# A two-pass-product descent kernel on one core: loops placed by empty instructions, every slab loaded in every pass, the gradient's turn moved to the second buffer

## The chip, the cores and the metric

The kernel runs on one core of a Trainium2 chip. The metric is the device time of one execution in microseconds (us). Three runs of the kernel before took 4542.61, 4548.84 and 4573.32 us.

## The reference

The reference normalizes an image batch by groups, makes a start value from a 3x3 convolution, and then takes five steps of gradient descent with a large matrix W_exp (8192 rows, 10368 columns, float32):

```python
y = relu(conv(x, Wff, P)); flat_y = pad(y).reshape(B, -1)      # 32 x 10368
def step(fy, _):
    r = flat_x - fy @ W_exp.T                                  # 32 x 8192
    e = sqrt(sum(r * r))
    grad = -(r / e) @ W_exp                                    # 32 x 10368
    return (fy - LR * grad, e)
flat_y, _ = scan(step, flat_y, None, length=5)
return inner(flat_y) + conv(x, Wbyp, 0)
```

The result is added to x. Each of the five steps (the kernel calls them passes) uses all of W_exp twice: once for the residual r and once for the gradient.

## The kernel before, in words

W_exp does not fit on the chip. Its rows are cut into 42 slabs of 192 rows, and 128 rows that stay on the chip for the whole run (the kept part). A slab comes in five pieces by columns: four of 1536 KB and a last one of 1632 KB. There are two slab buffers, `slab[0]` and `slab[1]`.

A pass has 43 steps (`STEPS`), numbered 0 to 42: one for each slab and one, step 2, for the kept part. In a step two products run on TensorE, woven into each other by `step` (line 578). Product 1 (`product1`, line 510) is the product of the current f with this step's slab. It needs the slab transposed, which VectorE does ahead of it in ten chunks (`turn`, line 383) into four slots of the buffer `wT`. Product 2 (`product2` and `product2_last`, lines 548 and 563) multiplies the residual of the step before with the slab of the step before, and sums the gradient in six PSUM banks (`g_bank`). So a slab is used for product 1 in one step and for product 2 in the next. At the end of a step ScalarE copies y (line 327), TensorE folds it (line 537), and VectorE turns the residual (`turn_s`, line 414).

Loads are issued by SyncE (`load_slab`, line 232). A buffer's first four pieces are issued when product 2 has used them (`main_done`), which is after the third of ten chunks of a step; its last piece when `last_done` says so. ScalarE loads the rows of x for a step (`load_x`, line 279).

In the kernel before, the last two slabs of a pass stay in their buffers and are the first two of the next pass, so the order of the slabs turns by 40 from pass to pass, and a pass after the first loads 40 slabs: 202 loads in all.

Between two passes (`pass_end`, VectorE line 426, TensorE line 597) the kernel does the last product 2; sums the energy (line 436); TensorE spreads the sum (line 603), ScalarE takes its root (line 349), VectorE inverts and scales it; VectorE transposes the six banks of the gradient (lines 444 and 447) into `gT` and `gT_last`; TensorE moves their blocks back into PSUM (lines 609 and 617); and VectorE adds the gradient to f bank by bank (`step_f`, line 451). Product 1 of the next pass's first step (`first_step`, line 591) needs f bank by bank (`f_ready`) and its slab's turned chunks (`t_ready`). `gT` and `gT_last` lie in slots 2 and 3 of `wT`. So chunks 0 and 1 of the next pass are turned before the end of the pass, and chunks 2 and 3 only after the moves, between the first and the second f update.

On every engine the steps 4 to 41 of a pass are a hardware loop (`Fori`) of two steps, and all else is written out; each of the five passes has its own copy of the code. On TensorE the program's list has 28,757 instructions of 64 bytes. A loop body has 1,658 instructions, the first loop begins at instruction 2935 of the list, and each loop begins 5,691 after the one before.

Of the kernel before, what the change touches and what calls it, by code (L numbers as in the profile page):

```python
# [11 lines left out]
PASSES, LR = 5, 0.01  # L12
# [7 lines left out]
QUADS = 4  # L20
Q = P // QUADS
BANK = 512
# [4 lines left out]
XS = 6  # L27
# [6 lines left out]
BUFS = 2  # L34

STEPS = SLABS + 1
KEPT_STEP = 2
LOADS = SLABS // BUFS - 1
assert SLABS % 2 == 0 and KEPT_XS % 2 == 0


# [8 lines left out]
SLOTS_END = (4 * CHUNK + 2) * ROWS  # L50
HALVES = [288, 256]
assert sum(HALVES) == WIDTHS[4]

CONV_IMAGES = BANK // HW
CONV_ROUNDS = B // (CONV_IMAGES * QUADS)
# [7 lines left out]
def build(nc, x_in, wff_in, wbyp_in, w_pieces, w_last, w_kept, w_kept_last, out):  # L63
# [4 lines left out]
    with ExitStack() as ctx:  # L68
# [45 lines left out]
        ident = wT[:, SLOTS_END - P:SLOTS_END]  # L114


        gT = wT[:, SLOT_AT[2]:SLOT_AT[2] + QUADS * BANK]
        gT_last = wT[:, SLOT_AT[2] + QUADS * BANK:SLOT_AT[2] + QUADS * BANK + 2 * HALVES[0]]


        end_room = slab[0]
# [89 lines left out]
        @block.sync  # L211
        def _(sp):
            def load_piece(s, b, n):
                source = w_last[s] if n == PIECES - 1 else w_pieces[s, n]
                nc.sync.dma_start(piece_of(b, n), source).then_inc(landed[b][n], 16)  # L215

            sp.dma_start(x_in_rows, x_in.rearrange("b (g c) h w -> (b g) (c h w)", g=GN_GROUPS)
                         .rearrange("(t p) c -> p t c", p=P)).then_inc(x_loaded, 16)
            for n in range(PIECES):
                load_piece(0, 0, n)  # L220

            sp.wait_ge(f_ready, 6)
            sp.wait_ge(xn_stored, 16)
            sp.wait_ge(res_stored, 16 * QUADS)
            sp.wait_ge(f0_stored, 16 * QUADS * CONV_ROUNDS)
            for n in range(PIECES):
                load_piece(1, 1, n)
            for n in range(PIECES):
                source = w_kept_last if n == PIECES - 1 else w_kept[n]
                sp.dma_start(piece_of(None, n), source).then_inc(kept_landed[n], 16)  # L230

            def load_slab(s, b, used):

                sp.wait_ge(main_done, used)
                for n in range(PIECES - 1):
                    load_piece(s, b, n)
                sp.wait_ge(last_done, used)
                load_piece(s, b, PIECES - 1)

            for p in range(PASSES):  # L240
                for b in range(BUFS):
                    load_slab((p * (SLABS - BUFS) + BUFS + b) % SLABS, b, p * STEPS + b + 1)
                with sp.Fori(1, LOADS) as i:
                    for b in range(BUFS):
                        load_slab((i * BUFS + (p * (SLABS - BUFS) + BUFS + b)) % SLABS, b,
                                  i * BUFS + (p * STEPS + BUFS + b))

            sp.wait_ge(main_done, PASSES * STEPS - 1)
            sp.wait_ge(last_done, PASSES * STEPS - 1)
            for q in range(QUADS):  # L250
                sp.dma_start(res_end[q * Q:(q + 1) * Q], res_quarters[q]).then_inc(res_back, 16)
            sp.wait_ge(summed, 1)
            for q in range(QUADS):
                sp.dma_start(out_quarters[q], result[q * Q:(q + 1) * Q]).then_inc(out_stored, 16)
            sp.wait_ge(out_stored, 16 * QUADS)
# [22 lines left out]
        def _(act):  # L278
# [53 lines left out]
                                     accum_out=energy[:, bass.ds(at, 1)]).then_inc(squared, 1)  # L332

            for p in range(PASSES):
                first = p * (SLABS - BUFS)
                S = p * STEPS
                step(0, S, 0, 0, (first + 2) % SLABS)
                step(1, S + 1, 1, 1, (first + 3) % SLABS)
                step(2, S + 2, 0, None)
                step(3, S + 3, 1, 0, (first + 4) % SLABS)  # L340
                with act.Fori(0, SLABS // 2 - 3) as i:
                    for j in range(2):
                        step(i * 2 + (4 + j), i * 2 + (S + 4 + j), j, 1 - j,
                             (i * 2 + (first + 5 + j)) % SLABS)
                step(SLABS - 2, S + SLABS - 2, 0, 1, (first + SLABS - 1) % SLABS)
                step(SLABS - 1, S + SLABS - 1, 1, 0)
                step(SLABS, S + SLABS, 0, 1)
                act.wait_ge(e_total, p + 1)
                nc.scalar.activation(e_col[:, 1:2], e_sum_at, ACT.Sqrt).then_inc(e_root, 1)  # L349

        @block.vector
        def _(dve):
# [73 lines left out]
            def pass_end(p):  # L426
                last, final = p * STEPS + SLABS, p == PASSES - 1
                used = (last + 1) * CHUNKS - 1
                loads = loads_before(p + 1, 0)
                if not final:  # L430
                    turn(last + 1, 0, 0, 0, loads, used)
                turn_s(last, 1, 0)
                if not final:
                    turn(last + 1, 1, 0, 0, loads, used + 1)
                dve.wait_ge(squared, last + 1)
                nc.vector.tensor_reduce(e_col[:, 0:1], energy[:, :], AXIS_X, ALU.add).then_inc(e_sum, 1)
                dve.wait_ge(e_root, p + 1)
                nc.vector.reciprocal(e_col[:, 2:3], e_col[:, 1:2]).then_inc(e_step, 1)  # L438
                dve.wait_ge(e_step, p * 2 + 1)
                nc.vector.tensor_scalar(e_col[:, 3:4], e_col[:, 2:3], -LR, None, ALU.mult).then_inc(e_step, 1)  # L440

                dve.wait_ge(main_done, last + 1)
                for q in range(QUADS):
                    nc.vector.transpose(gT[:, q * BANK:(q + 1) * BANK], g_bank[q][:, :]).then_inc(g_turned, 1)  # L444
                dve.wait_ge(last_done, last + 1)
                for h in range(2):
                    nc.vector.transpose(gT_last[:, h * HALVES[0]:(h + 1) * HALVES[0]],
                                        g_bank[4 + h][:, 0:HALVES[0]]).then_inc(g_turned, 1)
                dve.wait_ge(e_step, p * 2 + 2)

                def step_f(n):
                    dve.wait_ge(g_moved, p * 2 + (2 if n >= 4 else 1))
                    at, cols = (STARTS[4] + (n - 4) * HALVES[0], HALVES[n - 4]) if n >= 4 else (STARTS[n], BANK)
                    here = fT[:, at:at + cols]
                    nc.vector.scalar_tensor_tensor(here, g_bank[n][:, 0:cols], e_col[:, 3:4], here,  # L455
                                                   ALU.mult, ALU.add).then_inc(f_ready, 1)

                step_f(0)

                dve.wait_ge(g_moved, p * 2 + 2)  # L460
                for n in range(1, 6):
                    if not final:
                        for half in range(2 if n < PIECES else 0):
                            turn(last + 1, 2 * n + half, 0, 0, loads, False if n == 1 else None)
                    step_f(n)

            for p in range(PASSES):
                S = p * STEPS
                if p == 0:
                    for n in range(SLOTS, CHUNKS):  # L470
                        turn(0, n, 0, 0, 1)
                step(S + 1, 1, 1, loads_before(p, 0), 0)
                step(S + 2, None, 0, 1, 1)
                step(S + 3, 0, 1, loads_before(p, 1), None)
                with dve.Fori(1, SLABS // 2 - 1) as i:
                    for j in range(2):
                        step(i * 2 + (S + 2 + j), 1 - j, j, i + (loads_before(p, 0) + j), j)
                step(S + SLABS, 1, 0, loads_before(p, LOADS), 0)
                pass_end(p)

            dve.wait_ge(f_ready, (PASSES + 1) * 6)
# [8 lines left out]
        def _(pe):  # L490
# [106 lines left out]
            def pass_end(p):  # L597
                last = p * STEPS + SLABS
                pe.wait_ge(s_ready, last + 1)
                product2(1, range(XS), False, final=True)  # L600
                product2_last(1, range(XS // 2), False)
                pe.wait_ge(e_sum, p + 1)
                nc.tensor.matmul(e_sum_at, quarter_ones[:, :], e_col[:, 0:1], start=True, stop=True).then_inc(e_total, 1)
                product2_last(1, range(XS // 2, XS), False, final=True)

                pe.wait_ge(g_turned, p * 6 + 4)
                for q in range(QUADS):
# [17 lines left out]
            pe.wait_ge(x_zeroed, 2)  # L625
            for p in range(PASSES):
                S = p * STEPS
                first_step(p)
                step(S + 1, 1, 1, 0, loads_before(p, 0), first=True)
                step(S + 2, None, 0, 1)  # L630
                step(S + 3, 0, 1, None, loads_before(p, 1))
                with pe.Fori(1, SLABS // 2 - 1) as i:
                    for j in range(2):
                        step(i * 2 + (S + 2 + j), 1 - j, j, j, i + (loads_before(p, 0) + j))
                step(S + SLABS, 1, 0, 0, loads_before(p, LOADS))
                pass_end(p)


# [32 lines left out]
```

## Time and profile before

| what | us |
|---|---|
| median of three runs | 4548.84 |
| the profiled execution's own time | 4557.88 |
| its span, from the first to the last instruction | 4556.1 |
| TensorE matmuls busy | 4168.4 (91%) |
| VectorE busy | 3820.3 (84%) |
| ScalarE busy | 207.4 (5%) |
| DMA traffic | 1634.93 MB, mean 359 GB/s |
| packets of the instruction queue q8 | 238, 3.90 MB |

The profile is of one execution. Busy time is summed over the whole span; matmuls are pipelined, so a busy TensorE is not one at its peak. The granted clock is the share of full speed that TensorE was given. A row of the windows view has the stretch, its length, the busy time and count of instructions of TensorE's matmuls, its weight loads, VectorE, ScalarE and GpSimd in this order, the granted clock, the DMA share and the rate. The stretches here are cut at starts of the copies of y (line 327).

### The profile page before, as it was taken

The page shows a single profiled execution, that of the slowest core. Times are in us where ns is not written, and L with a number is a line of the kernel's source. Part 1 is how long each engine was busy: PE and PEld are TensorE (multiplying, and loading weights), DVE is VectorE, ACT ScalarE, POOL GpSimd, SP SyncE. Part 2 cuts the span into 40 slices and gives each one's busy share as a digit, 9 for nine tenths or more (in the row PEclk, how much of TensorE's full clock was granted, in tenths as well). Part 3 has the DMA queues.
Part 4 walks back from the last instruction along what each step waited for, and adds up shares of the span by engine and source line. Part 5 has one row for each costly group of instructions (what it writes and reads, how often), then busy time and mean ns, then how long its engine had stood idle before and what let it go on. Part 6 is the DMA issues. An engine that isn't in the chain of part 4 may idle for free.

```text
span 4556.1 us, 187783 instructions
## 1 busy us (share of the span) xinstructions
PE 4168.4 (91%) x87698; PEld 2160.7 (47%) x87698; DVE 3820.3 (84%) x2473; ACT 207.4 (5%) x656; POOL 6.6 (0%) x14
## 2 busy tenths in 40 slices
PE   4999998988888889989999998999999989999998
PEld 2454544444434444444455554444555544455554
DVE  5898888878777678888889888888889978899997
ACT  0000000000000000000000000000000000000000
POOL 0000000000000000000000000000000000000000
PEclk9999999999999999999999999999999999999999
DMA  8899998858778788839999995799999948999997
GB/s 294 362 410 378 403 374 366 366 217 336 323 319 353 318 364 357 368 147 397 391 406 413 410 411 237 323 393 400 401 410 410 411 201 353 400 409 411 410 411 292
DMA packets 164520, 1634.93 MB, mean 359 GB/s; under 512 B 20304, under 2 KB 32944, under 8 KB 33968
## 3 DMA queue, kind: packets, MB, share of 16 engines
q1 hardware_dynamic: 147072, 1616.97, 86.3%
q10 hardware_dynamic: 17200, 13.98, 1.3%
q8 instruction: 238, 3.90, 0.3%
q14 instruction: 10, 0.08, 0.0%
HBM read 1626.40 MB, written 4.47 MB: 358 GB/s over the span
## 4 chain that ended last, share of the span: by engine, by line
PE 79%; DMA 10%; DVE 5%; issue 4%; ACT 1%; SPq 0%; POOL 0%; DVEq 0%; ACTq 0%; POOLq 0%
PE bank L557 33%; PE bank L522 31%; PE bank L571 11%; DMA slab<-w_pieces 9%; DVE wT L398 4%; PE bank L544 3%; ACT y_sb L327 1%; DMA slab<-w_last 1%; DVE fT L455 0%; DVE wT L444 0%; PE bank L499 0%; PE bank L534 0%; SPq L215 0%; DVE sT L418 0%; DMA slab<-f_scratch 0%
## 5 line engine op out<-in xcount | busy, mean ns | idle before, releaser
L398 DVE STREAM_TRANSPOSE wT<-slab 128x1536 f32<-128x1536 f32 (+1 forms) x2150 | 3658.4, 1753 | 409.6 <-PE bank L522 214.2
L522 PE MATMUL bank<-wT,fT 128*32 128x192 f32 (+1 forms) x34830 | 1823.0, 331 | 176.3 <-issue 65.6
L522 PEld LDWEIGHTS bank<-wT,fT 128*32 128x32 f32 x34830 | 1060.6, 110 | 1230.1 <-DVE wT L398 504.3
L557 PE MATMUL bank<-slab,sT 32*32 32x512 f32 x40960 | 1561.5, 606 | 39.2 <-issue 35.4
L557 PEld LDWEIGHTS bank<-slab,sT 32*32 32x32 f32 x40960 | 536.7, 103 | 680.9 <-issue 615.7
L571 PE MATMUL bank<-slab,sT 64*64 64x256 f32 (+1 forms) x10240 | 717.5, 398 | 3.0 <-issue 2.9
L571 PEld LDWEIGHTS bank<-slab,sT 64*64 64x64 f32 x10240 | 417.6, 132 | 216.1 <-issue 138.1
L418 DVE STREAM_TRANSPOSE sT<-bank 128x384 f32<-128x384 f32 (+1 forms) x215 | 123.0, 572 | 229.8 <-PE bank L544 229.4
L544 PE MATMUL bank<-y_sb,fold_to 128*128 128x192 f32 (+1 forms) x860 | 196.3, 351 | 98.5 <-ACT y_sb L327 98.5
L327 ACT ACTIVATE y_sb<-bank 128x192 f32<-128x192 f32 (+1 forms) x215 | 70.7, 329 | 3843.4 <-PE bank L534 3843.4
L544 PEld LDWEIGHTS bank<-y_sb,fold_to 128*128 128x128 f32 x860 | 133.3, 189 | 179.2 <-ACT y_sb L327 179.2
L331 ACT ACTIVATE squares<-sT 128x384 f32<-128x384 f32 (+1 forms) x215 | 111.9, 520 | 388.7 <-DVE sT L418 388.7
L534 PE MATMUL bank<-x_rows,minus_fold 128*32 128x192 f32 x420 | 103.3, 328 | 0.0
L499 PE MATMUL bank<-slab,y_sb 128*32 128x512 f32 x96 | 12.1, 663 | 48.6 <-POOL slab L275 48.6
L534 PEld LDWEIGHTS bank<-x_rows,minus_fold 128*32 128x32 f32 x420 | 46.5, 111 | 0.1
L331 ACT ACTIVATION_READ_ACCUMULATOR squares<-sT (+1 forms) x215 | 40.1, 187 | 0.0
L438 DVE RECIPROCAL e_col<-e_col 128x1 f32<-128x1 f32 x5 | 0.8, 164 | 36.1 <-ACT e_col L349 36.1
L405 DVE TENSOR_TENSOR slab<-bank,slab 128x512 f32<-128x512 f32 x4 | 2.8, 692 | 33.1 <-PE bank L506 33.0
L499 PEld LDWEIGHTS bank<-slab,y_sb 128*32 128x32 f32 x96 | 3.4, 121 | 56.4 <-issue 56.4
L455 DVE SCALAR_TENSOR_TENSOR fT<-bank,e_col,fT 128x512 f32<-128x512 f32 (+2 forms) x30 | 18.5, 642 | 3.6 <-PE bank L609 3.6
L444 DVE STREAM_TRANSPOSE wT<-bank 128x512 f32<-128x512 f32 x20 | 12.5, 682 | 0.0
L609 PE MATMUL bank<-wT,fold 32*32 32x512 f32 x160 | 5.8, 600 | 7.3 <-DVE wT L444 7.3
(48 smaller groups left out, 59.0 us busy)
## 6 DMA issues: line engine op xcount, KB each, us to landing
slab<-w_pieces SPq DMA_DIRECT2D x808, 1536.0 KB, 12.8
slab<-w_last SPq DMA_DIRECT2D x202, 1632.0 KB, 15.7
x_rows<-xn_scratch ACTq DMA_DIRECT2D x202, 24.0 KB, 5.5
slab<-w_kept SPq DMA_DIRECT2D x4, 1024.0 KB, 25.8
slab<-xn_scratch ACTq DMA_DIRECT2D x3, 1024.0 KB, 12.5
f_scratch<-slab ACTq DMA_DIRECT2D x16, 81.0 KB, 1.9
slab<-f_scratch ACTq DMA_DIRECT2D x4, 324.0 KB, 5.5
slab<-w_kept_last SPq DMA_DIRECT2D x1, 1088.0 KB, 30.8
```

Source lines behind the costliest of these rows:

```text
L327: nc.scalar.activation(y_sb[:, 0:xs * Q], y_bank[parity][:, 0:xs * Q], ACT.Copy).then_inc(y_copied, 1)
L331: nc.scalar.activation(squares[:, 0:xs * 2 * B], sT[:, 0:xs * 2 * B], ACT.Square, accum_out=energy[:, bass.ds(at, 1)]).then_inc(squared, 1)
L398: nc.vector.transpose(to, of).then_inc(t_ready, 1)
L418: nc.vector.transpose(sT[:, 0:cols], y_bank[parity][:, 0:cols]).then_inc(s_ready, 1)
L444: nc.vector.transpose(gT[:, q * BANK:(q + 1) * BANK], g_bank[q][:, :]).then_inc(g_turned, 1)
L455: nc.vector.scalar_tensor_tensor(here, g_bank[n][:, 0:cols], e_col[:, 3:4], here, ALU.mult, ALU.add).then_inc(f_ready, 1)
L499: last = nc.tensor.matmul(banks[r][k * C:(k + 1) * C, :], wff[:, kh, :], x_shift[:, b0:b0 + CONV_IMAGES, kh * H:kh * H + HW], start=(kh == ...
L522: done = nc.tensor.matmul(y[k * B:(k + 1) * B], fT[:, block * B:(block + 1) * B], turned[:, i * rows:(i + 1) * rows], start=(block < QUADS ...
L534: nc.tensor.matmul(y[k * B:(k + 1) * B], minus_fold[:, :], x[:, 0:rows], start=False, stop=True).then_inc(y_done, 1)
L544: last = nc.tensor.matmul(to[:, half], fold_to[:, half].rearrange("p q b -> p (q b)"), y_sb[:, 0:xs * Q], start=True, stop=True)
L557: last = nc.tensor.matmul(g_bank[q][n * B:(n + 1) * B, :], sT[rows, at:at + B], piece_of(b, n)[rows, x * BANK:(x + 1) * BANK], start=first ...
L571: last = nc.tensor.matmul(g_bank[4 + pair][2 * h * B:2 * (h + 1) * B, 0:HALVES[h]], sT[rows, 2 * x * B:2 * (x + 1) * B], piece_of(b, 4)[ro ...
```

## The change

- A pass begins with slab 0 and loads all 42 slabs: `LOADS` is 21, slab 0 and slab 1 of the next pass are loaded at the end of a pass, and there are 210 loads. The x rows follow the same order.
- `gT` and `gT_last` lie in the fourth piece of `slab[1]`. The load of that piece at a pass's end waits for the moves (`g_moved`).
- VectorE turns chunks 2 and 3 of the next pass before the gradient's transposes; these no longer stand behind the root of the energy; the first two f updates follow each other.
- TensorE spreads the energy's sum before the last part of product 2, not in its middle.
- TensorE executes `2 * FILL[p]` waits for a semaphore that has been raised long before, ahead of each pass.

```diff
-LOADS = SLABS // BUFS - 1
+LOADS = SLABS // BUFS
...
+FILL = [122, 0, 138, 0, 138]
...
-        gT = wT[:, SLOT_AT[2]:SLOT_AT[2] + QUADS * BANK]
-        gT_last = wT[:, SLOT_AT[2] + QUADS * BANK:SLOT_AT[2] + QUADS * BANK + 2 * HALVES[0]]
+        at_piece = slab[1][:, XS * STARTS[3]:XS * STARTS[4]]
+        gT = at_piece[:, 0:QUADS * BANK]
+        gT_last = at_piece[:, QUADS * BANK:QUADS * BANK + 2 * HALVES[0]]
...
-            def load_slab(s, b, used):
+            def load_slab(s, b, used, moved=None):
                 sp.wait_ge(main_done, used)
                 for n in range(PIECES - 1):
+                    if n == 3 and moved is not None:
+                        sp.wait_ge(g_moved, moved)
                     load_piece(s, b, n)
                 sp.wait_ge(last_done, used)
                 load_piece(s, b, PIECES - 1)
             for p in range(PASSES):
+                if p > 0:
+                    load_slab(0, 0, p * STEPS - 1)
+                    load_slab(1, 1, p * STEPS, moved=p * 2)
                 for b in range(BUFS):
-                    load_slab((p * (SLABS - BUFS) + BUFS + b) % SLABS, b, p * STEPS + b + 1)
-                with sp.Fori(1, LOADS) as i:
+                    load_slab(BUFS + b, b, p * STEPS + b + 1)
+                with sp.Fori(1, LOADS - 1) as i:
...
+            for b in range(BUFS):
+                act.wait_ge(x_landed[b], 16 * (PASSES * LOADS + 1))
...
                 nc.vector.tensor_reduce(e_col[:, 0:1], energy[:, :], AXIS_X, ALU.add).then_inc(e_sum, 1)
+                if not final:
+                    for n in range(2, SLOTS):
+                        turn(last + 1, n, 0, 0, loads, False)
+
+                dve.wait_ge(main_done, last + 1)
+                for q in range(QUADS):
+                    nc.vector.transpose(gT[:, q * BANK:(q + 1) * BANK], g_bank[q][:, :]).then_inc(g_turned, 1)
                 dve.wait_ge(e_root, p + 1)
...
-                dve.wait_ge(main_done, last + 1)
-                for q in range(QUADS):
-                    nc.vector.transpose(gT[:, q * BANK:(q + 1) * BANK], g_bank[q][:, :]).then_inc(g_turned, 1)
                 dve.wait_ge(last_done, last + 1)
...
                 step_f(0)
-                dve.wait_ge(g_moved, p * 2 + 2)
-                for n in range(1, 6):
+                step_f(1)
+                for n in range(2, 6):
                     if not final:
                         for half in range(2 if n < PIECES else 0):
-                            turn(last + 1, 2 * n + half, 0, 0, loads, False if n == 1 else None)
+                            turn(last + 1, 2 * n + half, 0, 0, loads)
                     step_f(n)
...
                 product2(1, range(XS), False, final=True)
-                product2_last(1, range(XS // 2), False)
                 pe.wait_ge(e_sum, p + 1)
                 nc.tensor.matmul(e_sum_at, quarter_ones[:, :], e_col[:, 0:1], start=True, stop=True).then_inc(e_total, 1)
-                product2_last(1, range(XS // 2, XS), False, final=True)
+                product2_last(1, range(XS), False, final=True)
...
             for p in range(PASSES):
                 S = p * STEPS
+                for _ in range(2 * FILL[p]):
+                    pe.wait_ge(consts, 1)
                 first_step(p)
```

## Rows read from the trace of the kernel before

**Rows 1.** The page: the span, and the chain that ended last, by engine.
```profile
span 4556.1 us, 187783 instructions
...
PE 79%; DMA 10%; DVE 5%; issue 4%; ACT 1%; SPq 0%; POOL 0%; DVEq 0%; ACTq 0%; POOLq 0%
```

**Rows 2.** Windows, a loop each: stretch, us, busy (count)s, clock, DMA share, GB/s.
```profile
166.61:957.01 790.40, 740.49 (x15504) 381.08 (x15504) 668.85 (x418) 35.95 (x115) 0.00 (x0) 0.98 0.93 381
1066.41:1945.28 878.87, 770.06 (x15504) 386.54 (x15504) 674.98 (x419) 35.96 (x114) 0.00 (x0) 0.94 0.84 344
2056.53:2807.18 750.65, 722.72 (x15504) 378.31 (x15504) 669.77 (x419) 35.97 (x115) 0.00 (x0) 1.00 0.97 401
2916.13:3669.09 752.96, 723.09 (x15504) 377.99 (x15504) 668.39 (x418) 35.96 (x114) 0.00 (x0) 1.00 0.97 399
3780.60:4525.99 745.39, 723.33 (x15504) 379.00 (x15504) 666.00 (x417) 35.96 (x114) 0.00 (x0) 1.00 0.98 404
```

**Rows 3.** DMA kinds, pass 0's loop, 200 to 920: packets, MB, share of 16 engines.
```profile
q8 instruction: 36, 0.59, 0.3%
```

**Rows 4.** DMA kinds, pass 1's loop, 1100 to 1900.
```profile
q8 instruction: 90, 1.47, 0.7%
```

**Rows 5.** DMA kinds, pass 2's loop, 2090 to 2780: every queue there.
```profile
q1 hardware_dynamic: 25207, 278.83, 98.2%
q10 hardware_dynamic: 1680, 0.86, 0.4%
```

**Rows 6.** Windows: one long step; 11 steps and 24 steps of pass 2.
```profile
421.78:450.64 28.86, 21.92 (x408) 10.30 (x408) 17.97 (x11) 0.95 (x3) 0.00 (x0) 0.88 0.69 278
...
2077.11:2300.68 223.57, 208.58 (x4488) 108.55 (x4488) 196.32 (x122) 10.41 (x34) 0.00 (x0) 1.00 0.96 394
2320.13:2786.97 466.84, 455.91 (x9792) 239.57 (x9792) 420.82 (x264) 22.71 (x72) 0.00 (x0) 1.00 1.00 411
```

**Rows 7.** Timeline of the long step: start, us, what, [idle before <-releaser].
```profile
429.01 0.85 PEld L522 LDWEIGHTS bank<-wT,fT 128*32 128x32 f32 x16 [6.22 <-DVE wT L398]
```

**Rows 8.** Timeline of the boundary between passes 2 and 3.
```profile
2809.16 6.58 PE L557 MATMUL bank<-slab,sT 32*32 32x512 f32 x192 [0.68 <-DVE sT L418]
...
2817.58 1.67 PE L571 MATMUL bank<-slab,sT 64*64 64x288 f32 x24
...
2818.16 2.50 DVE L444 STREAM_TRANSPOSE wT<-bank 128x512 f32<-128x512 f32 x4
2820.58 0.80 DVE L447 STREAM_TRANSPOSE wT<-bank 128x288 f32<-128x288 f32 x2
...
2820.71 1.15 PE L609 MATMUL bank<-wT,fold 32*32 32x512 f32 x32 [1.46 <-DVE wT L444]
...
2822.11 0.75 DVE L455 SCALAR_TENSOR_TENSOR fT<-bank,e_col,fT 128x512 f32<-128x512 f32 x1 [0.72 <-PE bank L609]
2822.78 3.43 DVE L398 STREAM_TRANSPOSE wT<-slab 128x1536 f32<-128x1536 f32 x2
...
2822.92 1.51 PE L522 MATMUL bank<-wT,fT 128*32 128x192 f32 x32 [0.40 <-DVE fT L455]
...
2826.76 3.42 DVE L398 STREAM_TRANSPOSE wT<-slab 128x1536 f32<-128x1536 f32 x2
...
2826.89 2.79 PE L522 MATMUL bank<-wT,fT 128*32 128x192 f32 x32 [2.47 <-DVE fT L455]
```

**Rows 9.** Windows: from y of step 42 to y of the next step 0, two boundaries.
```profile
957.01:990.52 33.51, 21.91 (x458) 12.59 (x458) 25.23 (x27) 1.12 (x4) 0.00 (x0) 0.95 0.01 2
1945.28:1980.38 35.10, 23.78 (x458) 13.05 (x458) 25.37 (x27) 1.12 (x4) 0.00 (x0) 0.85 0.01 2
```

**Rows 10.** TensorE's semaphore instructions by line: ns min/median/max, first and last start.
```profile
L625 PEldq EVENT_SEMAPHORE  x1: 3750/3750/3750, 61.4 to 61.4; - x1
...
L593 PEldq EVENT_SEMAPHORE  x1: 51/51/51, 75.8 to 75.8; - x1
...
L512 PEldq EVENT_SEMAPHORE  x50: 51/51/51, 75.9 to 3700.8; - x50
```

More of the change, by code:

```diff
@@ L240, in _ @@
             for p in range(PASSES):
+                if p > 0:
+                    load_slab(0, 0, p * STEPS - 1)
+                    load_slab(1, 1, p * STEPS, moved=p * 2)
                 for b in range(BUFS):
-                    load_slab((p * (SLABS - BUFS) + BUFS + b) % SLABS, b, p * STEPS + b + 1)
-                with sp.Fori(1, LOADS) as i:
+                    load_slab(BUFS + b, b, p * STEPS + b + 1)
+                with sp.Fori(1, LOADS - 1) as i:
                     for b in range(BUFS):
-                        load_slab((i * BUFS + (p * (SLABS - BUFS) + BUFS + b)) % SLABS, b,
-                                  i * BUFS + (p * STEPS + BUFS + b))
+                        load_slab(i * BUFS + (BUFS + b), b, i * BUFS + (p * STEPS + BUFS + b))
             sp.wait_ge(main_done, PASSES * STEPS - 1)
@@ L334, in _ @@
             for p in range(PASSES):
-                first = p * (SLABS - BUFS)
                 S = p * STEPS
-                step(0, S, 0, 0, (first + 2) % SLABS)
-                step(1, S + 1, 1, 1, (first + 3) % SLABS)
+                step(0, S, 0, 0, 2)
+                step(1, S + 1, 1, 1, 3)
                 step(2, S + 2, 0, None)
-                step(3, S + 3, 1, 0, (first + 4) % SLABS)
-                with act.Fori(0, SLABS // 2 - 3) as i:
+                step(3, S + 3, 1, 0, 4)
+                with act.Fori(0, SLABS // 2 - 2) as i:
                     for j in range(2):
[L343 to L347, printed above, removed]
+                        step(i * 2 + (4 + j), i * 2 + (S + 4 + j), j, 1 - j, (i * 2 + (5 + j)) % SLABS)
+                step(SLABS, S + SLABS, 0, 1, 1)
                 act.wait_ge(e_total, p + 1)
                 nc.scalar.activation(e_col[:, 1:2], e_sum_at, ACT.Sqrt).then_inc(e_root, 1)
+            for b in range(BUFS):
+                act.wait_ge(x_landed[b], 16 * (PASSES * LOADS + 1))
         @block.vector
@@ L477, in _ @@
                         step(i * 2 + (S + 2 + j), 1 - j, j, i + (loads_before(p, 0) + j), j)
-                step(S + SLABS, 1, 0, loads_before(p, LOADS), 0)
+                step(S + SLABS, 1, 0, loads_before(p, LOADS - 1), 0)
                 pass_end(p)
@@ L634, in _ @@
                         step(i * 2 + (S + 2 + j), 1 - j, j, j, i + (loads_before(p, 0) + j))
-                step(S + SLABS, 1, 0, 0, loads_before(p, LOADS))
+                step(S + SLABS, 1, 0, 0, loads_before(p, LOADS - 1))
                 pass_end(p)
```

## The prediction

> **What bounds the kernel now.** I read the page first: the span, and the chain of waits by engine, which is 79% TensorE and only 10% transfers [rows 1]. That is a mean over stages, so I cut the span at the copies of y on ScalarE (line 327), which come once in a step, and asked for one window for each pass, from the copy of step 4 to that of step 42: 38 steps of the same work [rows 2]. The reader is to see five equal counts of matmuls (15504) and five different times: 790.4, 878.9, 750.7, 753.0, 745.4 us. Passes 0 and 1 are long, and in them the DMA share falls (0.93, 0.84) with the rate, so transfers do not bound them. Next I asked for the DMA kinds inside the loops. Pass 0 has 36 instruction packets, pass 1 has 90 [rows 3, 4]; pass 2 has none [rows 5], and neither have passes 3 and 4. One packet is 0.59 MB / 36 = 16.4 KB. Pass 0 has 4 steps over 27 us and pass 1 has 10 over 29 us, so nine packets go with each. Last, the step with a burst against a clean one: 28.86 us at a granted clock of 0.88 against 466.84 / 24 = 19.45 us at 1.00 [rows 6]. In it TensorE stands still for 6.22 us; the timeline names a transpose as releaser, but that chunk had been turned long before, and instruction packets arrive just then [rows 7]. So passes 0 and 1 lose time because their loop's code is loaded again now and then, and the other loops keep it.
>
> What differs is where the loops lie. The program's list has 28,757 TensorE instructions of 64 bytes, so a packet holds 256. A loop body is 1,658 of them (816 matmuls, 816 weight loads, 26 register and branch instructions), 6.48 packets, and the loops begin 5,691 apart. Counted from the start of the program, the last instruction of the loops of passes 0 to 4 lies at 240, 43, 102, 161, 220 in its block of 256. On that circle the two bad loops are neighbours (240 with 4 such bursts, 43 with 10), and the clean ones lie together from 102 to 220. If the true origin is shifted by 19 to 35 instructions, the bad bodies are just those that touch eight blocks and the clean ones touch seven.
>
> In clean stretches there is a second, smaller loss: in pass 2 the first 11 steps take 223.57 / 11 = 20.32 us with a DMA share of 0.96, the next 24 take 19.45 at 1.00 [rows 6]. In the slow ones the loads have fallen behind after the kept step, and the queue runs dry for a moment in each step.
>
> **The change, part by part.** The sum is made against the profiled execution, 4557.88 us, span 4556.1 [rows 1]; the median of the runs is 4548.84, 9 lower, about one burst.
>
> *The empty instructions' place.* Two waits make one instruction: seven waits ahead of the first matmul (lines 621 to 625, 593, 512) show as three semaphore instructions, one at each of lines 625, 593 and 512 [rows 10], the seventh riding on the weight load. So the empties are 122, 138 and 138 instructions. That moves the ends of the loops to 106, 165, 106, 165, 106. The places 106 and 165 are within four instructions of 102 and 161, where passes 2 and 3 run clean now. Hence I take all five loops as clean, at the mean of the three clean passes, (750.65 + 752.96 + 745.39) / 3 = 749.7 us [rows 2]. Pass 0: 749.7 - 790.4 = -40.7. Pass 1: 749.7 - 878.9 = -129.2. The slow first steps stay in it; what the loops would do with none of them is 38 x 19.45 = 739.1, and with all of them 38 x 20.32 = 772.2, so the bounds are -53 and +113 over five passes. I stay at the mean: the kept step that starts the lock is unchanged.
>
> The Trainium skill speaks against this part: Advanced Engine Details and Errata, section ISA Cache, says that there are only two lines of 256 instructions, and Runtime: NRT & Kernel Launch, section Instruction fetch mechanics, that a branch to a target outside that window forces a fetch; the same places also give TensorE 128 KB. By two lines every iteration would fetch all of its body wherever it lies, and the sum would lose both loop terms; rows 5 show the branch taken with no packet at all, so the measurement decides for a body that can stay.
>
> *The empty instructions' price.* No row shows a run of them. One is 51 ns long, and two in a row, at lines 593 and 512, start at 75.8 and 75.9, so about 0.1 us apart [rows 10]. I take 0.1, the nearest row in kind; the lower bound is 0.051, and below that zero, if they overlap. In pass 0 the 122 cost 12.2 us from 61.4, where the first wait begins, and end at 73.6, under the wait for the first turned f that ends at 75.8 [rows 10]: nothing, with 2 us to spare. Between passes they stand behind the moves of g and ahead of product 1, with nothing over them but the boundary's own waits.
>
> *The boundary without empties* (0 to 1 and 2 to 3), in the times of rows 8. Product 2 ends at 2809.16 + 6.58 = 2815.7. Now the transposes of g start at 2818.16, held by the root behind half of the last product. Moved ahead, they run from 2815.8 to 2818.3. TensorE does the sum's matmul and both halves of the last product until 2817.58 + 1.67 = 2819.3, the same work to the same end; the last transposes (0.80) end at 2820.1; the moves start at 2819.3 instead of 2820.71, and the first f update follows 1.4 after them as now, at 2820.7 instead of 2822.11. The two turns behind it (3.43) have already run under product 2, where VectorE waits. The second update follows at once and chunk 4 is turned when the first chunk has been used (0.81 + 0.75 after the update began), at 2822.3, or some 0.1 later for the semaphore, instead of 2826.76. Gain 4.4 each, 8.8 for two. Its cover is product 2: if piece 1 of the new slab landed more than 4 us late, it would go. In the last pass there are no turns to save: 1.4.
>
> *The boundary with empties* (1 to 2, 3 to 4). The sequencer reaches them when the last moves are issued, about 0.5 after their transposes, 2820.6; 138 x 0.1 = 13.8 later is 2834.4. The first chunk then runs at the lower clock level, 1.2 GHz, as after the idle time now (2.79 us for two chunks against 1.51 [rows 8]), 1.4 us. Chunk 4 is turned at 2835.8, 9.0 later than now; with 0.051 us it is 2.2 later, with zero 4.4 earlier. Two of them: +18.0 (bounds -8.8 and +18.0).
>
> *Eight more loads.* A slab is 4 x 1536 + 1632 KB, at 411 GB/s 19.4 us; eight are 155 us. Between y of step 42 and y of the next step 0 the DMA share is 0.01 for 33.5 to 35.1 us [rows 9]. Slab 0 is issued where every step issues its slab. Slab 1 follows when product 2 ends; its queue time ends some 33 us after the copy of y, and its last piece is turned late in step 1, over 10 us after that. SyncE's new wait before piece 3 ends at 2821.7, while pieces 0 to 2 are still queued behind slab 0; behind it stand only the rest of slab 1 and slab 2, which waits for step 1 in any case. Nothing. ScalarE's two added waits and the register changes: nothing, they are outside the chain.
>
> Sum: -40.7 - 129.2 - 8.8 + 18.0 - 1.4 = -162.1, so 4557.9 - 162.1 = **4396 us**, 3.4% below the median.
>
> **Rivals.** *The lock holds through all passes*, since eight more loads keep the queue full at each start: for it, the 1% by which clean steps are ahead of the loads; against it, passes 2 to 4, which all leave it. 4396 + 113 = 4509 at most, some 4450 to 4509 in part. *The loops are not placed* (waits already satisfied are dropped, or place is not the cause; this is also where the two-line rule leads): passes 0 and 1 as now. 4558 - 4 x 4.4 - 1.4 = 4539 if dropped, 4558 - 8.8 + 18.0 - 1.4 = 4566 if kept. Against it stand rows 5. *The loads are bare*: 4396 + 155 = 4551; against it, the idle queue of rows 9. *Slower: each wait is an instruction of its own.* Then 244, 276 and 276 empties put the ends at 228, 31, 110, 169, 248. Pass 1 stays bad (31 lies between 240 and 43), pass 4 becomes bad (248, +41), and pass 0 keeps its 41 or loses it; 276 x 0.1 costs 13.8 more at each boundary, and 244 x 0.1 passes its cover by 10. 4558 + (0 to 41) - 8.8 - 1.4 + 2 x (9.0 + 13.8) + 10 = 4603 to 4644. It decides when waits stop sharing an instruction, and rows 10 speak against it.
>
> **Numbers.** Forecast 0.84, the lock 0.06, not placed 0.05, loads bare 0.02, slower 0.03. The likeliest gives 4396. The range goes down by the cheap empties (-14, at 0.051 us 4382) and by part of the lock that goes (-20), to 4362; up by clock and pieces at the boundaries, one burst or two, and a part of the lock (+44), to 4440. Measurements of this kernel tell 1% from no change, 45 us: faster takes the forecast and most of the lock, 0.89; within it lie the rest of the lock, loops not placed and bare loads, 0.08; slower 0.03.
>
> **What would show it.** No instruction packets inside any of the five loops; 745 to 753 us for each 38 steps; boundaries of some 29 and 44 us in turn; 398 more semaphore instructions on TensorE, and their spacing; a DMA share near 0.9 in the first 33 us of a boundary. Bursts in pass 0 or 1, or new ones in 2 to 4, would make the prediction wrong; so would steps of 20.3 us to the end of a pass.

## The result, and the profile after

Four runs of the changed kernel took 4368.01 us in the median (4357.76 to 4369.15); four of the kernel before 4556.62 (4542.61 to 4573.32). The ratio is 0.958, with a 95% interval of 0.954 to 0.962: faster by 4.2%. The forecast was 4396, from 4362 to 4440. The kernel before has another median in each session below; probably the number of its bursts (nine instruction packets that one iteration loads again) varies from one execution to the next, but only one execution of it was profiled.

The profiled execution took 4367.33 us. Its page, with the span, TensorE and VectorE, the instruction queue, and the chain that ended last:

```profile
span 4365.5 us, 188278 instructions
...
PE 4114.1 (94%) x87698; PEld 2156.1 (49%) x87698; DVE 3804.7 (87%) x2473; ACT 207.4 (5%) x656; POOL 6.6 (0%) x14
...
q8 instruction: 113, 1.85, 0.2%
...
PE 90%; DVE 3%; issue 3%; DMA 2%; ACT 2%; ACTq 0%; POOL 0%; DVEq 0%; POOLq 0%; SPq 0%
```

The queue that loads code moved 113 packets instead of 238. The program's 28,757 instructions and the 398 new ones make 113.9 blocks of 256, so 113 packets are each block loaded once: no loop loaded its own again. In the chain, transfers fell from 10% to 2% [rows 1].

Windows of the changed kernel, a loop each, cut at the copies of y as in [rows 2]: stretch, us, busy (count) of matmuls, weight loads, VectorE, ScalarE, GpSimd, granted clock, DMA share, GB/s.

```profile
168.62:911.16 742.54, 723.96 (x15504) 379.10 (x15504) 666.23 (x419) 35.96 (x114) 0.00 (x0) 1.00 1.00 409
1017.94:1760.16 742.22, 723.49 (x15504) 379.52 (x15504) 665.32 (x418) 35.96 (x114) 0.00 (x0) 1.00 1.00 410
1880.98:2622.07 741.09, 723.57 (x15504) 379.57 (x15504) 665.72 (x419) 35.96 (x115) 0.00 (x0) 1.00 1.00 410
2727.12:3468.78 741.66, 723.72 (x15504) 379.49 (x15504) 665.99 (x419) 35.96 (x114) 0.00 (x0) 1.00 1.00 410
3591.82:4337.10 745.28, 723.39 (x15504) 378.51 (x15504) 666.03 (x417) 35.96 (x115) 0.00 (x0) 1.00 0.99 404
```

All five are alike, at a granted clock of 1.00. The two bad ones of [rows 2] became shorter by 47.9 and 136.7 us, and the three clean ones by 0.1 to 11.3 as well. In the loop of pass 0 no row of the instruction queue is left. The DMA kinds in it, from 200 to 880 us (packets, MB, share of 16 engines), against [rows 3]:

```profile
q1 hardware_dynamic: 25147, 278.02, 99.6%
q10 hardware_dynamic: 1680, 0.86, 0.4%
```

The four boundaries, from the copy of y of step 42 to that of the next step 0, in the same columns, against [rows 9]; the second and the fourth have 138 empties (the empty instructions that `FILL` adds):

```profile
911.16:942.40 31.24, 23.70 (x458) 12.88 (x458) 25.58 (x27) 1.12 (x4) 0.00 (x0) 0.84 0.99 414
1760.16:1805.61 45.45, 23.60 (x458) 13.47 (x458) 25.45 (x27) 1.12 (x4) 0.00 (x0) 0.81 0.67 278
2622.07:2651.81 29.74, 23.21 (x458) 12.93 (x458) 25.45 (x27) 1.11 (x4) 0.00 (x0) 0.89 1.00 419
3468.78:3516.09 47.31, 26.02 (x458) 14.31 (x458) 25.58 (x27) 1.12 (x5) 0.00 (x0) 0.78 0.66 274
```

The DMA share went from 0.01 to 0.99 and 1.00 without empties, and to 0.67 and 0.66 with them: the eight added loads fill what lay idle. The timeline of the boundary from pass 1 to 2 (start, us, engine, line, operation, [idle before, releaser]) shows what the empties cost:

```profile
1762.14 5.12 PE L566 MATMUL bank<-slab,sT 32*32 32x512 f32 x137 [0.68 <-DVE sT L425]
1763.74 3.42 DVE L405 STREAM_TRANSPOSE wT<-slab 128x1536 f32<-128x1536 f32 x2
1768.18 2.27 PE L566 MATMUL bank<-slab,sT 32*32 32x512 f32 x55 [0.92 <-issue]
1770.49 2.51 DVE L450 STREAM_TRANSPOSE slab<-bank 128x512 f32<-128x512 f32 x4 [3.32 <-PE bank L566]
1775.15 1.41 DVE L465 SCALAR_TENSOR_TENSOR fT<-bank,e_col,fT 128x512 f32<-128x512 f32 x2 [0.40 <-PE bank L617]
1790.04 5.35 PE L531 MATMUL bank<-wT,fT 128*32 128x192 f32 x64 [14.48 <-issue]
1791.67 3.44 DVE L405 STREAM_TRANSPOSE wT<-slab 128x1536 f32<-128x1536 f32 x2 [15.12 <-PE bank L531]
```

The two f updates follow each other at 1775.15, 13 us after product 2 began. Then TensorE waits for nothing that the profile shows, 14.48 us, while it goes through 138 empties: 14.48 / 138 = 0.105 each. Behind them it runs at a granted clock of 0.50, which is 1.2 GHz, up to 1795.4: 5.35 us for 64 matmuls, where 32 take 1.51 at 1.00 [rows 8]. The first row has another small stall: product 2 stops after 137 of 192 matmuls for 0.92 us, goes on 1.6 us after an instruction packet has landed (at 1766.6), and ends at 1770.45, 8.31 after its start, where it took 6.58 before [rows 8].

### The profile page after: what moved, and what is told of

It reads as the page before. It is cut to its first block, busy times and chain, and to the rows that moved or that the text cites. A ratio compares the mean times of both kernels' runs of the same rounds, so it can differ in the third digit from the quotient of the medians.

```text
span 4365.5 us, 188278 instructions
## 1 busy us (share of the span) xinstructions
PE 4114.1 (94%) x87698; PEld 2156.1 (49%) x87698; DVE 3804.7 (87%) x2473; ACT 207.4 (5%) x656; POOL 6.6 (0%) x14
## 4 chain that ended last, share of the span: by engine, by line
PE 90%; DVE 3%; issue 3%; DMA 2%; ACT 2%; ACTq 0%; POOL 0%; DVEq 0%; POOLq 0%; SPq 0%
PE bank L531 37%; PE bank L566 33%; PE bank L580 15%; PE bank L553 4%; DVE wT L405 3%; DMA slab<-w_pieces 2%; ACT y_sb L336 2%; DVE fT L465 0%; PE bank L543 0%; PE bank L508 0%; DMA slab<-f_scratch 0%; PE bank L617 0%; DVE sT L425 0%; ACTq L323 0%; DVE fT L419 0%
## 5 line engine op out<-in xcount | busy, mean ns | idle before, releaser
L566 PE MATMUL bank<-slab,sT 32*32 32x512 f32 x40960 | 1515.7, 598 | 8.3 <-issue 4.7
L450 DVE STREAM_TRANSPOSE slab<-bank 128x512 f32<-128x512 f32 x20 | 12.5, 685 | 17.3 <-PE bank L566 17.3
```

Of the source, the lines that this page charges most:

```text
L566: last = nc.tensor.matmul(g_bank[q][n * B:(n + 1) * B, :], sT[rows, at:at + B], piece_of(b, n)[rows, x * BANK:(x + 1) * BANK], start=first ...
```

## The experiments

**Without empties.** The changed kernel, all counts zero.

```diff
-FILL = [122, 0, 138, 0, 138]
+FILL = [0, 0, 0, 0, 0]
```

> The changed kernel with FILL all zero, so that the five loops lie where they lay before (ends at 240, 43, 102, 161, 220 in their blocks of 256). Theory (place decides whether a loop keeps its code): bursts of nine instruction packets come back in passes 0 and 1 alone, those 38 steps take some 790 and 880 us instead of 742, and all four boundaries take 30 to 31 us; 4367 + 48 + 137 - 15 - 17 = about 4520 us. Rival (the bursts went for another reason, such as the loads or the boundary): no bursts, 4367 - 32 = 4335 us.

It took 4499.86 us. Its windows of the loops of passes 0 to 2 (columns as above):

```profile
166.72:944.78 778.06, 732.48 (x15504) 379.31 (x15504) 670.76 (x419) 35.99 (x114) 0.00 (x0) 0.99 0.95 391
1050.97:1923.38 872.41, 771.08 (x15504) 386.93 (x15504) 673.11 (x419) 36.01 (x115) 0.00 (x0) 0.94 0.86 350
2028.27:2770.49 742.22, 723.72 (x15504) 379.21 (x15504) 665.47 (x419) 36.01 (x114) 0.00 (x0) 1.00 0.99 409
```

Passes 0 and 1 have the bursts again, 2 and 9 of them (18 and 81 instruction packets); passes 2 to 4 have none. With two bursts in pass 0 instead of four the two loops are 12 and 8 us shorter than expected, and the time is 20 us less. So the rest of the change does not cure the loops. Its four boundaries are 29.39, 29.30, 29.66 and 31.21 us.

**The empties alone.** The kernel before with `FILL` and the waits of it, and nothing else.

> The kernel before with the empty instructions and nothing else. Theory: no bursts in any loop; boundaries of 33.5 us without empties and 46 to 48 with them (14.6 us of empties behind the last moves, begun 1 us later than in the changed kernel). With 742 us for each loop the sum is 4376 us; if the slow first steps belong to the turned order of the slabs, passes 2 to 4 keep 6 to 14 us of them and it is 4390 to 4400. Rival (place alone is not enough): bursts stay in passes 0 and 1, 4570 us or more.

The median is 4383.64 us (4382.30 to 4384.35), the ratio 0.960 (0.953 to 0.968). No loop has a burst; they take 743.56, 741.48, 747.63, 741.36 and 744.66 us. The empties alone bring nearly the whole gain (the changed kernel has 0.958, and 0.960 in another session). Two boundaries, the first without and the second with empties:

```profile
910.96:944.99 34.03, 21.19 (x458) 12.20 (x458) 25.37 (x27) 1.12 (x5) 0.00 (x0) 0.98 0.01 2
1764.59:1809.97 45.38, 23.03 (x458) 13.43 (x458) 25.33 (x27) 1.11 (x5) 0.00 (x0) 0.81 0.01 2
```

Against the changed kernel, the boundary without empties is 2.8 us longer here and the one with them is the same (45.38 and 45.45): there the two turns of the old order lie beside the empties, and to move them ahead gains nothing. The order of the slabs, which still turns here, does not cost steps either.

**Other places.** The changed kernel with ends at 230, 20, 80, 92 and 250 in their blocks, to find the edges of the bad stretch.

```diff
-FILL = [122, 0, 138, 0, 138]
+FILL = [246, 243, 1, 209, 99]
```

> The changed kernel with FILL = [246, 243, 1, 209, 99], which puts the ends of the five loops at 230, 20, 80, 92 and 250 in their blocks of 256; its boundaries are long and only its loops are read. Theory (a loop loses its code when it touches eight blocks instead of seven, with an origin shifted by 19 to 35): 250 and 20 have bursts, 80 has them too, 230 and 92 lie at the edges and one shift must explain both; the bad stretch is 121 wide. Rival (bad only near the two places seen): 80 and 92 clean.

It took 5081.38 us. The five loops:

```profile
180.88:923.96 743.08, 723.20 (x15504) 379.07 (x15504) 667.40 (x419) 36.00 (x114) 0.00 (x0) 1.00 1.00 410
1055.46:1922.45 866.99, 761.98 (x15504) 383.84 (x15504) 673.46 (x419) 35.99 (x114) 0.00 (x0) 0.95 0.86 352
2027.66:3014.01 986.35, 785.69 (x15504) 390.15 (x15504) 677.09 (x419) 36.01 (x115) 0.00 (x0) 0.88 0.76 310
3143.55:4135.38 991.83, 783.15 (x15504) 389.90 (x15504) 677.01 (x419) 36.01 (x114) 0.00 (x0) 0.89 0.76 309
4254.89:5051.18 796.29, 743.76 (x15504) 381.86 (x15504) 668.22 (x417) 36.00 (x114) 0.00 (x0) 0.98 0.93 379
```

Pass 0 has no burst, the others have one in 9, 18, 18 and 4 of their 19 iterations. With the places seen before, 230, 102, 106, 161, 165 and 220 are clean, and 240, 250, 20, 43, 80 and 92 are bad. The bad stretch begins between 230 and 240 and ends between 92 and 102. A body of 1,658 instructions touches eight blocks from 121 of the 256 places, and 121 fits between these edges if the origin is shifted by 19 to 25. Within the stretch the damage grows: 2 to 4 bursts at 240 and 250, 9 or 10 at 20 and 43, 18 at 80 and 92.

**A longer body.** The changed kernel with 45 more empties in each step of TensorE's loop, ahead of the fold of y. The body is then 1,748 instructions, 6.83 blocks, and the ends are 106, 205, 150, 165 and 220.

```diff
-FILL = [122, 0, 138, 0, 138]
+FILL = [32, 206, 52, 122, 162]
+IN_LOOP = 45
...
+                for _ in range(2 * empty):
+                    pe.wait_ge(consts, 1)
```

> The changed kernel with 45 empties more in each step of the loops, which makes a loop body 1,748 instructions (6.83 blocks), and FILL = [32, 206, 52, 122, 162], which puts the ends of the loops at 106, 205, 150, 165 and 220 in their blocks. Only its loops are read; each step takes some 4.8 us more. Theory (bursts come when a body touches eight blocks): the bad stretch is now 211 wide, so 106, 150 and 165 have bursts, 205 and 220 have none. Rival (only the place of the end counts, bad from 240 to 92): all five clean, as those places are with the shorter body.

It took 5770.16 us. The five loops:

```profile
168.97:1251.99 1083.02, 822.29 (x15504) 403.17 (x15504) 675.89 (x419) 35.97 (x114) 0.00 (x0) 0.84 0.70 283
1380.37:2289.10 908.73, 769.14 (x15504) 395.56 (x15504) 668.46 (x418) 35.98 (x114) 0.00 (x0) 0.93 0.81 334
2398.94:3493.38 1094.44, 833.02 (x15504) 407.08 (x15504) 675.57 (x419) 35.96 (x115) 0.00 (x0) 0.83 0.69 280
3614.67:4708.49 1093.82, 803.49 (x15504) 400.76 (x15504) 675.72 (x419) 35.96 (x114) 0.00 (x0) 0.84 0.69 280
4831.15:5739.93 908.78, 769.19 (x15504) 395.41 (x15504) 667.70 (x418) 35.97 (x114) 0.00 (x0) 0.93 0.81 331
```

The ends 106 and 165 are clean for the shorter body, and 150 lies between two clean ones; for this body all three are bad, with 18 bursts each. The instruction queue in the loop of pass 0, from 200 to 1250, has the 162 packets of its bursts and two more:

```profile
q8 instruction: 164, 2.69, 1.0%
```

The loops that end at 205 and 220 are clean, with no packet between their first and their last iteration. The place of the end alone does not explain that; the number of blocks that the body touches does, seven or eight.

By the Trainium skill, Runtime: NRT & Kernel Launch, section Instruction fetch mechanics, TensorE holds 128 KiB of code, is refilled in blocks of 16 KiB, and fetches the next block while it executes the current one. By these figures, as an estimate, eight blocks are held; seven and the one fetched ahead fit, eight and one do not. The edges agree with that, and so do the nine packets of a burst; no run here shows the size of the store itself.

**All loads, with the empties.** The kernel before with `FILL` and all 42 slabs loaded in each pass; its boundary's order and the place of the gradient stay.

```diff
-LOADS = SLABS // BUFS - 1
+LOADS = SLABS // BUFS
+FILL = [122, 0, 138, 0, 138]
...
+                if p > 0:
+                    load_slab(0, 0, p * STEPS - 1)
+                    load_slab(1, 1, p * STEPS)
```

> The kernel before with the empty instructions and with all 42 slabs loaded in every pass in the order of the changed kernel; the boundary's order of work is that of before, and gT stays in wT. Theory (the eight more loads lie under the boundaries): the same time as the empties alone within 5 us, boundaries of 33.5 and 46 to 48 us, DMA share near 0.9 in them. Rival (loads are bare): 155 us more than the empties alone, or a part of it where a first piece comes late. If the slow first steps belong to the turned order of the slabs, they go here and it is 10 to 25 us less than the empties alone.

The median is 4390.90 us (4381.72 to 4399.33), 7.3 above the empties alone; the two ranges overlap. So 63.7 MB more, 155 us of the queue at 411 GB/s, cost some 7 us and not 155. In the two profiles the four boundaries take 167.0 us against 159.8 with the empties alone, the same 7. A part of it is that product 2 waits for its code, at the boundary from pass 2 to 3 for 0.96 us:

```profile
2636.10 5.98 PE L559 MATMUL bank<-slab,sT 32*32 32x512 f32 x168 [0.68 <-DVE sT L420]
...
2643.04 1.12 PE L559 MATMUL bank<-slab,sT 32*32 32x512 f32 x24 [0.96 <-issue]
```

With the empties alone, where the data queue rests in the boundary, the same product runs unbroken at all four, here after pass 0:

```profile
912.94 6.58 PE L559 MATMUL bank<-slab,sT 32*32 32x512 f32 x192 [0.68 <-DVE sT L420]
```

**Chunks turned late.** The changed kernel without empties, with chunks 2 and 3 turned between the first and the second f update again.

```diff
-                if not final:
-                    for n in range(2, SLOTS):
-                        turn(last + 1, n, 0, 0, loads, False)
...
                 step_f(0)
+                if not final:
+                    for n in range(2, SLOTS):
+                        turn(last + 1, n, 0, 0, loads, False)
                 step_f(1)
```

> The changed kernel with no empties and with chunks 2 and 3 of the next pass turned between the first two f updates again, as before; gT stays in the second buffer and its transposes stay ahead of the root. Only its boundaries are read, against 29.3, 29.3, 29.7 and 31.2 us of the changed kernel with no empties. Theory (of the 4.4 us that a boundary gained, 3.0 are the two turns moved under product 2 and 1.4 the transposes moved ahead of the root): 32.3 to 34.2 us. Rival (the turns are hidden in either place): 29 to 31 us. In passes 0 and 1 bursts as with no empties.

It took 4554.71 us, with 3 and 10 bursts in passes 0 and 1. Its boundaries are 33.36, 31.84, 32.54 and 34.22 us, 32.99 in the mean, against 29.89 in the run without empties: the turns ahead are worth 3.1 us at a boundary without empties.

**A little less to load.** The changed kernel with half of each slab's last piece left out of the load.

> The changed kernel that leaves out half of every slab's last piece (816 of 1632 KB, from the second load of each buffer on), so the loads of a step take 17.4 us instead of 19.4. Left out: that half of the columns is read from what the buffer held. Theory (the slow steps of 19.6 to 21 us come from loads that fall behind after the kept step, with 1% to spare): steps 5 to 41 take 19.45 us in all five passes, loops of 740 to 742 us, against 741 to 756 us in the runs with the full piece. Rival (slow steps come from something other than the amount loaded): some passes keep five or more slow steps.

It took 4360.08 us. The first and the last loop:

```profile
167.87:908.50 740.63, 723.31 (x15504) 379.48 (x15504) 665.04 (x419) 36.00 (x115) 0.00 (x0) 1.00 0.90 367
...
3588.87:4329.85 740.98, 723.48 (x15504) 379.51 (x15504) 663.87 (x418) 36.00 (x114) 0.00 (x0) 1.00 0.89 364
```

All five lie between 740.4 and 741.4 us; only the steps at their two ends are slow. With a tenth less to load, the slow steps of [rows 6] are gone in all five passes of this one execution: they need loads near the limit.

**One fill, and one fill spread.** Two versions that pay less for the same places. In the first the changed kernel has empties ahead of passes 0 and 3 only; the ends are 102, 161, 220, 102 and 161. In the second the 79 of pass 3 stand inside its first step, where TensorE waits for VectorE's turns.

```diff
-FILL = [122, 0, 138, 0, 138]
+FILL = [118, 0, 0, 79, 0]
```

```diff
-FILL = [122, 0, 138, 0, 138]
+FILL = [118, 0, 0, 0, 0]
+SPREAD = {3: {4: 30, 6: 30, 8: 19}}
...
+                    for _ in range(2 * SPREAD.get(p, {}).get(n, 0)):
+                        pe.wait_ge(consts, 1)
```

> The changed kernel with FILL = [118, 0, 0, 79, 0]: the loops then end at 102, 161, 220, 102 and 161 in their blocks, the places in which passes 2, 3 and 4 of the kernel before ran without a burst, and 79 empties stand at one boundary instead of 138 at two. Theory: no bursts; boundaries of some 30 us except the one ahead of pass 3, which takes 30 + 79 x 0.106 + 1.5 = about 40 us; 4367 - 15.7 - 17.6 + 10 = 4344 us. Rival (220 is too near the edge between 230 and 240 when the boundary's timing differs): 4 or more bursts in pass 2, 4385 us or more.

> As the kernel with 118 and 79 empties, but the 79 stand inside the first step of pass 3, 30, 30 and 19 of them ahead of chunks 4, 6 and 8, where TensorE waits 2.2 to 2.5 us for the next f update. Theory (an empty costs nothing where TensorE waits anyway): 30 x 0.106 = 3.2 us lie mostly in those waits, that boundary takes 30 to 32 us, no bursts, 4334 us. Rival (empties delay the chain wherever they stand): 40 us there and 4344 us.

> The changed kernel once more, beside the two above on the same chip: 4358 to 4369 us, loops of 741 to 750 us without bursts.

In one session the changed kernel took 4381.55 us (4373.54 to 4382.60; ratio 0.960), one fill 4352.05 (4347.39 to 4365.74; ratio 0.953, 0.948 to 0.959), and the spread fill 4348.56 (4344.96 to 4360.19; ratio 0.953, 0.947 to 0.959). None has a burst. All three lie 8 to 15 us above what was expected; their profiles have loops of 750 us and more, by slow steps. The boundary from pass 2 to 3, first with one fill, then spread:

```profile
2622.30:2661.66 39.36, 24.79 (x458) 14.31 (x458) 25.58 (x27) 1.12 (x4) 0.00 (x0) 0.83 0.76 314
```

```profile
2621.76:2652.52 30.76, 23.51 (x458) 14.03 (x458) 25.58 (x27) 1.13 (x5) 0.00 (x0) 0.83 0.99 412
```

The same 79 empties cost 39.36 - 30.76 = 8.6 us more in a row ahead of the pass than under waits that were there anyway, where the boundary lies among the three without empties of the same run (29.66, 32.63 and 30.44). In whole times the two versions are not told apart: the medians differ by 3.5 us and the runs overlap. The spread version lies 33 us, 0.8%, below the changed kernel, its slowest of four runs below the fastest of that, taken alongside. In the profiled executions its four boundaries take 123.5 us against 151.9, 28 us less.

The changed kernel's two medians, 4368.01 and 4381.55, differ by slow steps that come and go, as far as the two profiles show: in the second session's two loops took 750.31 and 753.58 us, and all five 16.6 us more than in the first.

## Why the prediction was right, and where it missed

*The place: right.* The loops of passes 0 and 1 are clean, no packet comes between the first and the last iteration of any loop, and the runs with zero counts, with the empties alone, with other places and with a longer body all follow from seven or eight blocks. The shift was given as 19 to 35; the edges narrow it to 19 to 25. The rival that the loops are not placed falls.

The two-line rule of the Trainium skill (Advanced Engine Details and Errata, section ISA Cache) would have each iteration load its whole body, wherever it lies. The runs disagree for TensorE: loops of 6.48 and 6.83 blocks run through with no packet where they touch seven blocks.

*The loops' level: the term that was mis-sized.* The clean loops were taken at 749.7 us, as before, with the reason that the kept step still starts the slow steps. They took 742.6 in the mean: (749.7 - 742.56) x 5 = 35.7 us more gain, which is more than the whole miss of 4395.8 - 4367.3 = 28.5; the boundaries below, which cost more than forecast, hide a part of it. The lower bound, 739.1, was near. The step that failed is "I stay at the mean": slow steps need loads near the limit, as the run with less to load shows, but nothing here tells how many a pass will have. Their excess over 19.45 us a step is some 1 to 17 us a pass in the clean loops of all kernels with this body, so a good part of the 35.7 us is the luck of one execution: in the second session's profile the mean is 745.9. The rival that the lock holds through all passes because of the added loads falls: with all loads the row of slow steps ends by the 23rd of the 38 in every clean loop, and the changed kernel has fewer of them in this profile than the kernel before.

*The empties' price: right.* 0.1 was taken, 0.105 measured; the bounds of 0.051 and zero fall. The 122 in pass 0 cost nothing: they end at 76.3 us, and the turn of f that product 1 waits for runs from 75.59 to 78.47, late by the convolution and the moves of f ahead of it, and not by the empties. The rival that each wait is its own instruction falls with their number (397 of the 398 are in the trace) and with the places.

*The boundaries: the mechanism right, each a little short.* Forecast 29.1 without and 44.1 with empties; measured 31.24 and 29.74, 45.45 and 47.31, in all 7.3 us more. Product 2 was taken as unbroken. It waits for its code at all four boundaries of the changed kernel (0.23 to 0.92 us, 2.3 in all) and of that with all loads (0.30 to 1.08), where the data queue is busy, and at none with the empties alone, which has the same places and a resting queue; each time it goes on 1.3 to 1.6 us after a packet has landed. A busy queue does not always do it: without empties, at other places, three of the four boundaries are unbroken. That is shown; what the rest of the 7.3 is (the empties' 0.005 us more account for 1.4, and the granted clock in these stretches is 0.78 to 0.89) is not.

*The loads: nearly nothing, as said,* and within the spread. The word "nothing" left out that stall, which the added traffic brings.

*The start and the end.* The start was 2.0 us later than before, which was not in the sum; the end 1.7 earlier against 1.4 forecast.

What stays open: why slow steps begin or stop in one pass and not in the next, and why eight blocks bring a burst in 2 of 19 iterations at one edge of the bad stretch and in 18 at the other.

## What to carry to other kernels

Count the packets of the instruction queue inside each loop: if one copy of a loop has them and another copy of the same code has none, the place is at fault, and a few hundred empty instructions ahead of it are cheap. Put them where the engine waits anyway: 79 in a row cost 8.6 us, and under waits next to nothing. A loop mean taken from a kernel whose loads keep up by 1% has a chance part; put the range over its clean and its slow steps, and not the forecast on the mean.

## What the runs showed of the hardware

- TensorE keeps a loop's code between iterations or loads it again by its place and length, that is by the number of blocks it touches: the same body runs in 743 us at 230 and in 992 us at 92, with clock 1.00 and 0.89. Each edge is known to within ten places, and the number of bursts grows from 2 at one edge to 18 at the other.
- A burst is nine packets of 16.4 KB, the eight blocks that the body touches and one more. It costs some 13.5 us over two steps ((986.35 - 743.08) / 18, at 80), part of which is the lower granted clock after the idle time (0.88 in the step of [rows 6]).
- Code that runs straight on is fetched ahead unseen while the data queue rests (product 2 takes 6.58 us), and can come up to 1.08 us late while that is full.
- Empties on TensorE start 0.105 or 0.106 us apart for the most part, though each is 0.051 long.
